# Expert stage in written-out steps of 128 rows, with b1 carried in channel 0 of the rows

## What was changed

The experts' steps are of 128 rows (NS = 59), written out without loops, with rings of eight row buffers and result buffers and three hidden buffers. b1 rides along in channel 0: a normalised token sums to zero over its channels, so x2 @ W1 = x2 @ (W1 less its row 0 in every row). Row 0 of W1 is then free and holds b1, and channel 0 of the stored rows is the constant 1. The subtraction is done by GpSimd before attention from a second 2 MB input `w10`; the router's weights are treated in the same way. The expert's hidden values need no bias any more: ScalarE makes the high half by Relu from PSUM, VectorE the low half from PSUM in one instruction, and VectorE now also copies the transposed rows. The scales go into the gate at the router, the token numbers travel as integers, and a row buffer is reloaded when its scatter has landed.

```diff
-S = 2 * P
+S = P
 R = B * N + S
 DUMMY = E * R
 ROW = P + 2
 NS = (2 * B * N + E * (S - 1)) // S
-RING = 4
+RING = 8
+HR = 3
 ACT_TILES = 3
...
+        xin = sb("xin", [P, RING, ROW])
+        xeT = sb("xeT", [P, HR, 2 * S], F16)
+        yb = sb("yb", [P, RING, P])
+        w10_sb = [rowB[:].rearrange("p t c -> p (t c)")[:, k * WC:(k + 1) * WC] for k in range(E - 1)]
+        w10_sb.append(past[:].rearrange("p s e -> p (s e)"))
...
+            sp.dma_start(rowB[:].rearrange("p t c -> p (t c)")[:, 0:(E - 1) * WC], w10[:, 0:(E - 1) * WC])\
+                .then_inc(ld_w10, 16)
+            sp.dma_start(w10_sb[E - 1], w10[:, (E - 1) * WC:E * WC]).then_inc(ld_w10, 16)
...
-            def load_rows(i, u, row0):
...
+            def load_rows(n):
+                row = sp.value_load(tab_row[0:1, n:n + 1], min_val=0, max_val=DUMMY)
+                if n >= RING:
+                    sp.wait_ge(yb_free[n % RING], 16 * (n // RING))
+                if n == 0:
+                    sp.wait_ge(pads_stored, 16 * (E + 1))
+                    sp.wait_ge(dispatched, 16 * 2 * NT)
+                sp.dma_start(xin[:, n % RING, :], xbuf[bass.ds(row, S), :]).then_inc(xin_ready[n % RING], 16)
             sp.wait_ge(table_ready, 1)
-            row0 = row_of(slice(0, 1))
...
+            for n in range(NS):
+                load_rows(n)
...
+            pool.wait_ge(ld_w1, 16)
+            pool.wait_ge(ld_w10, 32)
+            for k in range(E):
+                pool.tensor_tensor(raw[k], raw[k], w10_sb[k], ALU.subtract).then_inc(w1_ready, 1)
+            pool.drain()
...
-            def give_back(i, u):
...
+            def give_back(n):
+                pool.wait_ge(y_ready, n + 1)
+                pool.indirect_dma_start(
+                    ybuf, bass.IndirectOffsetOnAxis(ap=xin[:, n % RING, ROW - 1:ROW].bitcast(I32), axis=0),
+                    yb[:, n % RING, :], None,
+                    bounds_check=2 * B * N - 1, oob_is_err=False).then_inc(yb_free[n % RING], 16)
+            for n in range(NS):
+                give_back(n)
...
-            def take_rows(i, u):
...
+            def high(n):
+                act.wait_ge(h_mm, n + 1)
+                nc.scalar.activation(huh[:, n % HR, :], ps[:, n % 4, :], ACT.Relu).then_inc(huh_ready, 1)
+            def weigh(n):
                 act.wait_ge(e_mm, n + 1)
-                act.wait_ge(wy_ready, n + 1 + RING)
...
+                nc.scalar.activation(yb[:, n % RING, :], ps[:, 6 + n % 2, 0:P], ACT.Copy,
+                                     scale=xin[:, n % RING, P:P + 1]).then_inc(y_ready, 1)
+            high(0)
+            high(1)
+            for n in range(NS):
+                if n + 2 < NS:
+                    high(n + 2)
+                weigh(n)
...
-                    own.tensor_scalar(gate[:, 2, a:z], gate[:, 1, a:z], 1.0, None, ALU.add)
+                    own.tensor_scalar(gate[:, 2, a:z], gate[:, 1, a:z], 1.0, sc12[:], ALU.add, ALU.mult)
...
-            own.tensor_scalar(cc[:], b2_sb[:], sc12[:], None, ALU.mult)
-            dve.wait_ge(c_mm, 1)
-            dve.drain()
-            own.tensor_tensor(cc[:], cc[:], ps[:, 1, 0:E], ALU.subtract)
-            dve.drain()
...
-            def hidden(i, u, at):
...
+            def take_rows(n):
+                dve.wait_ge(xe_mm, n + 1)
+                if n >= HR:
+                    dve.wait_ge(h_mm, n - HR + 1)
+                own.tensor_copy(xeT[:, n % HR, :], ps[:, 4 + n % 2, 0:S].bitcast(F16)).then_inc(xe_ready, 1)
+            def low(n):
+                dve.wait_ge(huh_ready, n + 1)
+                own.scalar_tensor_tensor(hul[:, n % HR, :], ps[:, n % 4, :], 0.0, huh[:, n % HR, :],
+                                         ALU.max, ALU.subtract).then_inc(hul_ready, 1)
+            take_rows(0)
+            take_rows(1)
+            take_rows(2)
+            low(0)
+            low(1)
+            for n in range(NS):
+                if n + 3 < NS:
+                    take_rows(n + 3)
+                if n + 2 < NS:
+                    low(n + 2)
...
-            pe.wait_ge(wl_ready, NCH)
...
...
-            def turn(i, u):
-
-                n = RING * i + u
-                pe.wait_ge(xin_ready[u % RING], 16 * (i + u // RING) + 16)
+            def turn(n):
+                pe.wait_ge(xin_ready[n % RING], 16 * (n // RING) + 16)
+                if n >= 2:
+                    pe.wait_ge(xe_ready, n - 1)
                 for q in range(2):
-                    for j in range(2):
-                        last = nc.tensor.transpose(
-                            ps[:, 4 + u % 2, 0:S].bitcast(F16)[:, q * S + j * P:q * S + (j + 1) * P],
-                            xin[:, u % RING, j, 0:P].bitcast(F16)[:, q * P:(q + 1) * P], identh[:])
+                    last = nc.tensor.transpose(ps[:, 4 + n % 2, 0:S].bitcast(F16)[:, q * S:(q + 1) * S],
+                                               xin[:, n % RING, 0:P].bitcast(F16)[:, q * P:(q + 1) * P], identh[:])
                 last.then_inc(xe_mm, 1)
-            def weights_at(e, chunk):
...
+            def weights(k, lo, c, e):
+                at = 2 * WC * k + WC * lo + c * P
+                return wall16[:, bass.ds(e * (2 * WC) + at, P)]
+            def up(n, e):
                 pe.wait_ge(xe_ready, n + 1)
-                xh, xl = xeT[:, u % 2, 0:S], xeT[:, u % 2, S:2 * S]
+                xh, xl = xeT[:, n % HR, 0:S], xeT[:, n % HR, S:2 * S]
                 for c in range(HC):
-                    w = weights_at(e, 0) + c * P
-                    last = three(ps[:, 2 * (u % 2) + c // 2, (c % 2) * S:(c % 2 + 1) * S],
-                                 (wall16[:, bass.ds(w, P)], wall16[:, bass.ds(w + WC, P)]), (xh, xl))
-                    if c % 2:
-                        last.then_inc(h_mm, 1)
+                    last = three(ps[:, n % 4, c * S:(c + 1) * S], (weights(0, 0, c, e), weights(0, 1, c, e)), (xh, xl))
+                last.then_inc(h_mm, 1)
             pick_cols = pick[:].rearrange("p e c -> p (e c)")
-            def down(i, u, e):
...
+            def down(n, e):
+                if n >= 2:
+                    pe.wait_ge(y_ready, n - 1)
+                y = ps[:, 6 + n % 2, 0:P]
+                mm(y, pick_cols[:, bass.ds(e * P, P)], c3[:], start=True, stop=False)
+                pe.wait_ge(hul_ready, n + 1)
                 for c in range(HC):
-                    if c % 2 == 0:
...
+                    hid = slice(c * S, (c + 1) * S)
+                    whi, wlo = weights(E, 0, c, e), weights(E, 1, c, e)
+                    mm(y, huh[:, n % HR, hid], whi, start=False, stop=False)
+                    mm(y, hul[:, n % HR, hid], whi, start=False, stop=False)
+                    last = mm(y, huh[:, n % HR, hid], wlo, start=False, stop=(c == HC - 1))
                 last.then_inc(e_mm, 1)
             pe.wait_ge(table_ready, 1)
             pe.wait_ge(wl_ready, NCH)
             pe.wait_ge(c3_ready, 1)
             pe.wait_ge(pick_ready, 1)
-            e0, e1 = expert_of(slice(0, 1)), expert_of(slice(1, 2))
...
+            words = [pe.value_load(tab_pack[0:1, k:k + 1], min_val=0, max_val=E ** PACK - 1) for k in range(NW)]
+            def expert_of(n):
+                return (words[n // PACK] >> (3 * (n % PACK))) & (E - 1)
+            turn(0)
+            turn(1)
+            e_up = [expert_of(0), expert_of(1)]
+            up(0, e_up[0])
+            turn(2)
+            up(1, e_up[1])
+            for n in range(NS):
+                if n + 3 < NS:
+                    turn(n + 3)
+                if n + 2 < NS:
+                    e_up.append(expert_of(n + 2))
+                    up(n + 2, e_up[n + 2])
+                down(n, e_up[n])
...
+        "w1": np.concatenate([a["L0_ffn_b1"].reshape(1, E * H), w1[1:]], 0),
+        "w10": np.concatenate([np.zeros((1, E * H), np.float32), np.repeat(w1[0:1], P - 1, 0)], 0),
```

More of the change, by code:

```diff
@@ L41 @@
 NS = (2 * B * N + E * (S - 1)) // S
-RING = 4
+RING = 8
+HR = 3
 ACT_TILES = 3
 PACK = 8
-NOWHERE = 16384.0
+NOWHERE = 16384
 WC = 512
@@ L50, with build @@
 NGR = len(GROUPS)
+NW = -(-NS // PACK)
+NSP = NW * PACK
 W_MAX, W_SCALE, W_SPLIT0 = 9, 10, 11
-def build(nc, x, wb, scale1, tables, filters, wr, w1, b1t, w2, b2, out):
+def build(nc, x, wb, scale1, tables, filters, wr, wr0, w1, w10, w2, b2, out):
     ctx = ExitStack()
@@ L94, in build @@
         wrh, wrl = sb("wrh", [P, E], F16), sb("wrl", [P, E], F16)
[L95 to L96 removed]
         mx_w = sb("mx_w", [P, NCH])
[L99 to L101 removed]
+        mx_part, mx_all = sb("mx_part", [P, 5]), sb("mx_all", [P, 5])
+        sc2, inv2 = sb("sc2", [P, 5]), sb("inv2", [P, 5])
+        inv_s, sc12 = sb("inv_s", [P, 1]), sb("sc12", [P, 1])
         cc = sb("cc", [P, E])
@@ L173, in build @@
[L173 to L179, removed]
+        past, pastn = sb("past", [P, NSP, E]), sb("pastn", [P, NSP, E])
+        ej, sj = sb("ej", [P, NSP]), sb("sj", [P, NSP])
+        step_e = sb("step_e", [P, NSP])
@@ new lines, in build @@
```

(180 more changed lines are left out.)

82 lines of the change are left out of this document (13 added, 69 removed).

## The computation

```python
# x: (4, 20000); N = 832 windows of 48 samples, stride 24; C = 128; E = 8; H = 512
h = tok(x)                                   # windows @ W + b, tanh norm, ball clamp
h = h + attn(layernorm(h))                   # q, k, v by spectral filters, softmax over 832 keys
x2 = layernorm(h).reshape(B * T, C)
probs = softmax(x2 @ W_router)
topk_p, topk_i = top_k(probs, 2)
topk_p = topk_p / topk_p.sum(-1, keepdims=True)
combine = (one_hot(topk_i, E) * topk_p[..., None]).sum(1)
out = 0
for e in range(E):
    hid = relu(x2 @ W1[e] + b1[e])
    out = out + combine[:, e:e + 1] * (hid @ W2[e] + b2[e])
return h + out
```

## The kernel as it stood

| | us |
|---|---|
| time, median of 3 runs | 361.72 |
| lowest and highest | 359.05, 363.01 |
| span of the profiled execution | 355.9 |
| TensorE busy | 254.0 (71%) |
| VectorE busy | 265.9 (75%) |
| ScalarE busy | 187.9 (53%) |
| GpSimd busy | 176.2 (50%) |

### Profiler output for the unedited kernel

One profiled execution on the slowest core, in us unless ns is written; L12 is line 12 of the kernel. 1 busy time (PEld: TensorE's weight loads), 2 busy tenths in 40 slices (PEclk: granted clock), 3 DMA queues, 4 the chain that ended last, 5 costly groups with the idle time before them and its releaser, 6 DMA issues.

```text
span 355.9 us, 9236 instructions
## 1 busy us (share of the span) xinstructions
PE 254.0 (71%) x2639; PEld 219.6 (62%) x2640; DVE 265.9 (75%) x939; ACT 187.9 (53%) x400; POOL 176.2 (50%) x209
## 2 busy tenths in 40 slices
PE   4931248699997599999974131999899899899100
PEld 4831135478885588777863121799799799799100
DVE  3677467589982889899888782699799799799255
ACT  3431138365674288777873200577577677677200
POOL 0130476601111188367588773167757767677500
PEclk9955588999999699999998555799999999999755
DMA  6910000000000012111121261222222222221098
GB/s 133 400 47 0 3 0 0 18 1 2 27 5 22 3 45 69 40 54 61 38 62 53 68 167 54 62 77 77 78 80 85 65 76 81 71 78 52 8 311 259
DMA packets 25717, 25.19 MB, mean 71 GB/s; under 512 B 7626, under 2 KB 23553, under 8 KB 25433
## 3 DMA queue, kind: packets, MB, share of 16 engines
q1 hardware_dynamic: 20592, 17.13, 16.1%
q0 software_dynamic: 4032, 6.89, 6.4%
q10 hardware_dynamic: 1064, 0.82, 0.9%
HBM read 13.22 MB, written 10.95 MB: 68 GB/s over the span
## 4 chain that ended last, share of the span: by engine, by line
PE 43%; issue 17%; DVE 15%; POOL 12%; DMA 5%; ACT 3%; DVEq 2%; SPq 2%; POOLq 1%
POOL xbuf L410 8%; PE ps L1048 6%; PE ps L1049 6%; PE ps L1050 6%; PE ps L1201 4%; PE ps L1268 4%; PE ps L1272 4%; PE ps L1269 4%; DMA yTl<-ybuf 3%; PE ps L1228 2%; PE ps L1155 2%; DVE nmax L782 2%; POOL rstd L417 2%; DVE wall L923 1%; POOL tmp L336 1%
## 5 line engine op out<-in xcount | busy, mean ns | idle before, releaser
L435 POOL DMA_INDIRECT ybuf<-yb,ixy x66 | 75.5, 1144 | 42.6 <-ACT yb L590 23.5
L993 DVE TENSOR_TENSOR v<-ps,nbs 128x512 f32<-128x512 f32 x68 | 45.7, 691 | 17.7 <-PE ps L1050 17.7
L1201 PE MATMUL ps<-v,probT 128*128 128x128 f32 x392 | 52.2, 286 | 4.3 <-DVE h L850 4.1
L580 ACT CAST xTh<-v 128x512 f16<-128x512 f32 x68 | 42.0, 618 | 22.9 <-DVE v L993 21.8
L1201 PEld LDWEIGHTS ps<-v,probT 128*128 128x128 f32 x392 | 47.3, 196 | 6.9 <-DVE h L850 5.1
L1005 DVE TENSOR_TENSOR xTl<-v,xTh 128x512 f16<-128x512 f32 x68 | 43.8, 685 | 0.1
L1268 PE MATMUL ps<-wall,xTh 128*128 x264 | 43.7, 219 | 0.0
L1269 PE MATMUL ps<-wall,xTl 128*128 x264 | 43.6, 219 | 0.0
L417 POOL TENSOR_TENSOR rstd<-veps,mhalf_c 128x1 f32<-128x1 f32 x28 | 16.4, 586 | 48.2 <-DVE veps L870 40.6
L523 ACT ACTIVATE prob<-ps,nbias,inv_s 128x832 f32<-128x832 f32 x28 | 29.3, 1046 | 19.5 <-DVE h L850 16.6
L1048 PE MATMUL ps<-xeT,wall 128*128 128x256 f16 x136 | 38.2, 281 | 0.0
(11 more groups left out here) (235 smaller groups left out, 635.0 us busy)
## 6 DMA issues: line engine op xcount, KB each, us to landing
xin<-xbuf SPq DMA_DIRECT2D x35, 130.0 KB
wall<-in_w SPq DMA_DIRECT2D x2, 2048.0 KB, 9.9
out<-h SPq DMA_DIRECT2D x4, 384.0 KB, 3.9
ybuf<-yb,ixy POOLq DMA_INDIRECT x66
rowB<-rowA SPq DMA_DIRECT2D x4, 192.0 KB, 2.4
prob<-ybuf SPq DMA_DIRECT2D x1, 768.0 KB, 5.1
probT<-ybuf SPq DMA_DIRECT2D x1, 768.0 KB, 6.8
yTh<-ybuf SPq DMA_DIRECT2D x1, 768.0 KB, 8.3
```

The costliest lines, as they stand in the source:

```text
L435: pool.indirect_dma_start(ybuf, bass.IndirectOffsetOnAxis(ap=ixy[:, u % RING, j:j + 1], axis=0), yb[:, u % RING, j, :], None, bounds_check ...
L580: nc.scalar.copy(huh[:, u % 2, q * 2 * S:(q + 1) * 2 * S], hu[:, u % 2, q * 2 * S:(q + 1) * 2 * S]).then_inc(huh_ready, 1)
L993: own.tensor_tensor(hu[:, u % 2, q * 2 * S:(q + 1) * 2 * S].rearrange("p (c n) -> p c n", c=2), ps[:, 2 * (u % 2) + q, :].rearrange("p (c ...
L1201: last = mm(ps[:, 6, 0:P], probT[:, u, i * P:(i + 1) * P], v32[:, b * T + i, :], start=(i == 0), stop=(i == T - 1))
```

## A guess before measuring

The prediction took TensorE to bound the expert stage before, and the ring of eight to set about 1.6 us a step after. Stage, tail and extra work summed as 361.7 - 6.5 - 3.5 + 1 = 352.7 us, between 344 and 363.

## Timing with the edit

| | before | after |
|---|---|---|
| time, median of 4 runs each (us) | 362.17 | 399.69 |
| lowest and highest (us) | 359.05, 363.01 | 398.32, 400.23 |
| span of the profiled execution (us) | 355.9 | 395.9 |
| the profiled execution's own time (us) | not given | 398.32 |

What follows compares the result with a forecast made beforehand.

Steps and rivals of the forecast that it cites:

- the expert stage is bound by TensorE before: Expert stage of the old kernel: TensorE sets the pace, a step of 256 rows recurring every 2.99 us.
- a new step takes what its 27 matmuls of 0.055 us take, 1.48 us,: Expert stage, TensorE: 27 matmuls and transposes of 128 columns in each halved step take 1.48 us.
- The register work: TensorE's sequencer, sixteen weight addresses a step: if a step takes 1.9 us, stage 117 us, kernel 370; chance of slower 0.16.
- The ring of eight row buffers: Expert stage: reloading a buffer only after its scatter landed makes a step about 1.6 us, the stage 99.5 us.
- GpSimd, at 1.28 us a scatter thought to come close to the limit,: Expert stage: GpSimd needs 0.98 us busy and 0.30 us issue a scatter, 1.28 us a step, still less than TensorE.
- The tail, the time behind the expert stage, 3.5 us less,: Behind the expert stage: one scatter and no loop end, about 2.5 us in place of 6.2, a gain of 3.5.
- About 1 us more before the expert stage,: Extra 2 MB load, GpSimd's eight subtractions and bias work moved into attention: perhaps 1 us more.
- the vector and scalar work removed was hidden: Expert stage: the vector and scalar work taken away was already hidden; no gain in time was counted for it.

## Review

### Why the prediction was wrong

**The main cause.** Halving the step from 256 to 128 rows kept the number of weight addresses in a step, 16 and one for the constant. Each is computed by a register instruction on TensorE's queue, and their number rose from 569 to 1,003. In both traces these instructions, where nothing else keeps them, start 0.124 us apart, though each one's row shows only 46 ns, so 17 of them take up the queue for 2.1 us, and for an estimated 2.4 us with the queue's other work in a step. With 256 rows they were handled while the array streamed 41 matmuls, 13 of them of 256 columns (0.11 us each): a step took 2.99 us, the stream alone. With 128 rows there are only 27 matmuls of 0.056 us, 1.5 us, to hide the same 17 behind, and the step takes 2.5 us. From the first transposition to the last weighing the expert stage went from 110.8 us (220.4 to 331.2) to 152.5 us (220.7 to 373.2). These 41.7 us, less 1.5 us that the work behind it became shorter, are the whole loss of 40 us of span. It is shown from three sides: with the experts fixed at build time, which removes all 17 and leaves the matmuls and the written-out form as they are, the kernel took 345.2 us in place of 399.7; with one address shared by the twelve matmuls of a layer, all still addressed by a register, 353.1 us; and the old kernel, in loops and with 256 rows, went from 360.6 to 396.2 us with eight more address computations in each step (its stage alone, which began 7.3 us late, took 142.8 us in place of 110.8). The last two are single runs, but their distance of 35 us and more is far outside the 5.5 us by which the runs of the kernel before differ among themselves.

The prediction, point by point:

- **That the expert stage is bound by TensorE before** was right: matmuls back to back at 0.055 us for 128 columns. That reading left out that this was the array's rate only because the queue had slack, and little of it: about 2.8 us of queue in a step of 2.99.
- **That a new step takes what its 27 matmuls of 0.055 us take, 1.48 us,** was the step that failed: it measured 2.51 us, set by TensorE's queue. The register work was named, but only as the strongest way to a slower time, with 1.9 us a step and 370 us for the kernel, and no row gave the 1.9. Even this rival was priced too low. The rows of the register instructions were in the trace before and weren't looked up; their duration alone would have misled, since 17 x 0.046 = 0.78 us seems to fit in 1.48, but their spacing of 0.124 us gives 2.1. The chance of slower, 0.16, was too small for a cost whose rows hadn't been read.
- **The ring of eight row buffers** (a buffer is reloaded only when its scatter has landed), forecast to set 1.6 us a step, was right as a mechanism and, partly by luck, in size, but hidden: in the changed kernel TensorE waited 0.7 us in all for loaded rows. With the register instructions gone the limit came out: mean step 1.60 us, where the array alone would take 1.51, and the stage from the first transposition (220.8 us) to the end of the last weighing (319.5 us) took 98.7 us, forecast 99.5. But the forecast had every step at 1.6 us, and 39 of 55 took 1.51; the mean came from a few late landings.
- **GpSimd, at 1.28 us a scatter thought to come close to the limit,** did not matter. It scattered once in 2.5 us and waited for ScalarE 99.1 us in all.
- **The tail, the time behind the expert stage, 3.5 us less,** was mis-sized. The end of the stage had been read off the chain at 327.85 us, but the last weighing before starts at 331.2 us; the 6.2 us counted as tail held a whole further step (and 6.2 less 2.5 is 3.7, not 3.5). From the start of the last weighing to that of the last scatter it went from 2.8 to 1.3 us, a gain of 1.5 us. The same reading made the old stage too short (106.0 us in place of 110.8; its start was read 1.4 us late as well), so the two errors largely cancel. In the old 110.8 us lie also four waits of TensorE at loop turns, 4.6 us in all, which the written-out form removed.
- **About 1 us more before the expert stage,** for the second 2 MB input and GpSimd's subtractions, was not seen. The load and the eight subtractions are there (seven of them take 1.27 us of GpSimd each), but the loads of expert rows at which the chain enters the stage landed at 221.9 us before and 221.8 after; that work was off the path.
- **That the vector and scalar work removed was hidden** was right: VectorE lost 39.2 us of busy time and ScalarE 22.7, and TensorE had waited for neither between 240 and 325 us.

The Trainium skill bears on two of these. "Advanced Engine Details and Errata", section Sequencer Loop, says that control instructions are executed in microcode while engine instructions can be read and queued beside them. That such work stays hidden only while enough matmuls are queued is this document's reading of it; the traces agree, with 0.056 us between matmuls while eight register instructions a step were hidden and 0.25 us for three matmuls when seventeen weren't. "TensorE: Matmul & The Clock Gate", section Wait — 56ns, not 53.3ns?, gives 55 to 56 ns between matmuls of 128 columns at the full clock; the run with fixed experts shows 1.51 us for 27, or 0.056.

### What to carry to other kernels

When a step is made smaller, count what it needs once a step and not once a row: address computations, register work and waits on the bound engine's own queue, and look up their rows in the trace (here under the matmul's source line, not in the busy time). Take the spacing of their starts and not their durations, here 0.124 us and not 0.046. The step then takes the larger of that sum and the stream of matmuls. By these numbers a computed address wants at least 0.124 / 0.056 = 2.2 matmuls of 128 columns, an estimate; the old step had 54 such widths for 17 addresses, the new one 27. With weights chosen at run time, give each computed address enough columns, as 256 rows did, or use one computed address for several matmuls. A limit that is worked out correctly, like the ring here, may stay invisible behind a larger one that wasn't priced.

### What the runs showed of the hardware that was not expected

- A fused register instruction shows 46 ns, but the next one starts 0.124 us after it, in both kernels, wherever nothing else keeps it. Removing nine a step gave 0.087 us each and adding eight in loops cost 0.12 us each. What the queue does in the rest of the 0.124 us isn't visible in the profile.
- The cost isn't linear. Of 17 register instructions a step, nine cost 0.78 us together, and the other eight, by the mean steps of 1.73 and 1.60 us, 0.13 us. Below the matmuls' own 1.51 us they are hidden for stretches; the step of 1.60 us is itself limited by late rows.
- Matmuls that take their address from a register run as fast (0.056 us) as those with a fixed one.
- Small operations and wait instructions on the same queue take up time as well: in the old kernel with eight more addresses, one of each (36 and 51 ns by their rows) stand in a gap of 0.46 us between the starts of matmuls at 282.21 and 282.67 us.
